# Two-layer cross-attention on eight cores: the second layer's scores in two row tiles of 64, its keys made earlier, its queries copied on chip

## The chip, the cores and the metric

The kernel runs on all 8 cores of one Trainium2 chip, each core working on one of the 8 batch entries with the same program. The metric is the device time of the slowest core in microseconds. A core has five engines that run side by side and meet only at semaphores: PE (TensorE, matmuls), DVE (VectorE), ACT (ScalarE), POOL (GpSimd) and SP (SyncE, which here only issues DMAs). ACT and POOL can issue DMAs too. Matmul results lie in PSUM, eight banks of 128 partitions by 512 fp32 values.

## The reference, cut to what matters

Two attention layers in a row, with an MLP between them:

```python
# layer one: 256 latents attend to 1601 context rows and to themselves, 16 heads of 16
q = latents @ q_w + q_b;  kv = concat([ctx, latents]) @ kv_w + kv_b
attn = softmax(where(mask, q.k / 16, -inf));  h = (attn @ v) @ out_w + out_b + latents
out = gelu(rmsnorm(h) @ w1 + b1) @ w2 + b2 + latents
# layer two: 256 rows attend to the 1601 context rows, 32 query heads on 8 key groups, depth 8
q = x @ Wq + bq;  k = ctx @ Wk + bk;  v = ctx @ Wv + bv
attn = softmax(q.k / sqrt(8) + mask);  x = (attn @ v) @ Wo + bo + x
y = (x - mean) / sqrt(var + eps) * gamma + beta
```

All of it is fp32. Mask entries of layer one that are zero drop a context row; a check of the masks at run time (the "flag") sends other mask patterns to a general path, which isn't run here. On the path that is timed, 705 keys count in layer one and 1601 in layer two.

## The kernel before, in words

**Precision.** Scores are made by bf16 matmuls that give fp32 accuracy: each fp32 operand is split into three bf16 pieces, and six products of pieces are stacked along the contraction. With depth 16 in layer one that is 6 x 16 = 96 rows, with depth 8 in layer two 6 x 8 = 48 rows. Two or three more rows hold ones on the key side and, on the query side, the negative row maximum in two bf16 pieces, so that the matmul subtracts the maximum by itself. All matmuls of layer two's scores use a stationary operand of 128 rows, of which the rest is zero.

**Jobs.** Work is cut in jobs of one group of 4 heads. Layer one has 8 jobs (4 groups for each of two blocks of 128 queries, `n` 0 to 7). Layer two has 10: groups 0 and 1 for each query block alone (`n` 8 to 11), then groups 2 to 7 for both blocks at once (`n` 12 to 17). The steps of a job:

- `scan`: PE makes scores with the queries as stationary operand (L2082), DVE takes the maximum of each row (L2349). In layer two, chunks of 512, 512 and 512 keys for each head and query block, and the last 65 keys of four heads in one bank.
- `max`, `turn`: DVE reduces the maxima and splits them (L2359 to L2363), PE turns them into rows (L2090), ACT copies them to SBUF (L2246), SP copies them on chip into the query tile (L1922).
- `fill`: PE makes the same scores again, turned, with 128 keys on the partitions and the maxima subtracted (L2102 in layer one, L2105 in layer two, 512 columns a bank); ACT takes the exponential into `probs` (L2258).
- `product`: PE multiplies with the values in four column tiles of 32 (L2126), for two blocks of keys in a row.
- `read`, `den`, `spread`, `proj`: ACT copies the sums, PE and DVE divide by the sum of the exponentials (L2135, L2370, L2142, L2379), PE projects (L2158, L2162).

**Banks.** Scans, fills and the small steps share a ring of 5 PSUM banks, 6 once layer one is through; `take` waits on PE for the last reader of the next bank.

**The order.** Every engine runs the same list `ORDER`, written by `order()` before the kernel is built: it has lanes of steps, keeps a clock for each engine, and places the step that could start first, with offsets in `FAVOUR`, `AHEAD` and `LEAD` (how many jobs scans may run ahead of fills). Within an engine the instructions run strictly in that order.

**Layer two's inputs.** Keys: `k1` projects (L2050), ACT and DVE split in three pieces (`pc_k1`), SP stores them in DRAM (L1941) and loads them back stacked (L1947), after the scores of layer one. Queries: after the MLP of a query block `q1` projects (L2200), ACT adds the bias (L2290), DVE makes the pieces (L2442 to L2448), SP stores six copies in DRAM (`store_q1`, L1956) and loads them stacked into `queries1` (`load_q1`, L1964), which POOL has zeroed (L1856). The MLP of query block 1 runs after that of block 0, beside this.

## Time and profile before

| | |
|---|---|
| time, median of 3 runs | 330.31 us (329.68 to 334.85) |
| profiled execution | 330.91 us, span of the slowest core 329.2 us |
| spans of the 8 cores | 321.2 to 329.2 us |
| PE busy | 267.3 us, 81% |
| DVE busy | 221.1 us, 67% |
| ACT busy | 168.7 us, 51% |
| POOL busy | 34.9 us, 11% |
| chain that ended last | PE 67%, DMA 15%, DVE 6%, SP's queue 4% |

A line of the profile names the engine, the line of kernel.py, the operation, and the tiles as out<-in; "x16" is a count of instructions, and times in brackets are idle time just before, with what ended it. PE is the matmuls, PEld the loading of their stationary operand; a fp32 matmul shows as two. Buffer numbers are left out of the names, so `s_queries` is the query tile of either layer. PE's durations overlap in a stream, as do those of DVE and ACT, so a pace is read from start to start.

### The profile page before, as it was taken

To read this page: it belongs to the slowest core of one execution; us is meant where nothing else is said; L and a number is where in the kernel's file an instruction comes from. 1 tells how busy PE (TensorE), PEld (TensorE's weight loads), DVE (VectorE), ACT (ScalarE), POOL (GpSimd) and SP (SyncE) were. 2 spreads that over 40 slices of the span, in tenths; PEclk is the share of its full clock that TensorE was granted. 3 is DMA by queue.
4 is the path that set the end of the run, shared out by engine and by line. 5 is a ranking of instruction groups with operands and counts; after the bars stand their busy time and mean duration, and the time that the engine had idled before them with its cause. 6 is when DMAs were issued, how large, how long until landed. Compare 5 with 4: busy or idle time off the path is not lost.

```text
span 329.2 us, 6723 instructions; the slowest of 8 cores (321.2 to 329.2 us)
## 1 busy us (share of the span) xinstructions
PE 267.3 (81%) x2611; PEld 150.2 (46%) x2611; DVE 221.1 (67%) x471; ACT 168.7 (51%) x337; POOL 34.9 (11%) x36
## 2 busy tenths in 40 slices
PE   7881619999898920395999999999999999999960
PEld 2560206777696910271454455434434444344440
DVE  6790826888258560269989999989997988921131
ACT  1510006786946040001578653776686676889830
POOL 8895000000020230010000000000000000000000
PEclk9798757999999995587999999999999999999996
DMA  7989693332001494304100000000000000000001
GB/s 170 258 179 187 128 191 105 94 135 66 4 16 18 106 106 62 50 1 83 16 2 1 2 2 2 1 2 2 2 0 2 3 0 2 0 2 3 0 4 39
DMA packets 15423, 16.87 MB, mean 51 GB/s; under 512 B 7767, under 2 KB 13800, under 8 KB 15144
## 3 DMA queue, kind: packets, MB, share of 16 engines
q1 hardware_dynamic: 15384, 16.37, 23.4%
q8 instruction: 23, 0.38, 0.5%
q14 instruction: 16, 0.13, 0.1%
HBM read 12.76 MB, written 3.53 MB: 49 GB/s over the span
## 4 chain that ended last, share of the span: by engine, by line
PE 67%; DMA 15%; DVE 6%; SPq 4%; issue 2%; ACT 2%; DVEq 0%; ACTq 0%
PE s_psum L2126 20%; PE s_psum L2082 16%; PE s_psum L2105 13%; DMA s_kp<-s_pc_k 6%; DVE s_m_parts L2349 4%; PE s_psum L2102 3%; DMA s_qp<-s_pc_q 3%; PE s_psum L2191 3%; DMA s_queries<-s_m_turned 2%; PE s_psum L2162 2%; DMA s_hT<-in_ctxT 2%; PE s_psum L2142 2%; SPq L1956 2%; DMA s_queries<-s_qp 1%; PE s_psum L2033 1%
## 5 line engine op out<-in xcount | busy, mean ns | idle before, releaser
L2349 DVE TENSOR_REDUCE s_m_parts<-s_psum 128x1 f32<-128x512 f32 (+3 forms) x272 | 155.4, 628 | 43.9 <-PE s_psum L2082 43.1
L2258 ACT ACTIVATE s_probs<-s_psum 128x512 f32<-128x512 f32 (+1 forms) x256 | 135.6, 599 | 53.7 <-PE s_psum L2105 42.8
L2082 PE MATMUL s_psum<-s_keys,s_queries 128*128 128x512 bf16 (+2 forms) x320 | 91.8, 346 | 36.0 <-DMA s_queries<-s_qp 20.5
L2126 PE MATMUL s_psum<-s_probs,s_values 128*32 128x128 f32 (+3 forms) x1424 | 74.2, 327 | 1.4 <-ACT s_probs L2258 1.0
L2105 PE MATMUL s_psum<-s_queries,s_keys 128*128 128x512 bf16 (+1 forms) x208 | 68.6, 382 | 0.3 <-DMA s_queries<-s_m_turned 0.3
L2082 PEld LDWEIGHTS s_psum<-s_keys,s_queries 128*128 128x128 bf16 x320 | 26.1, 100 | 73.9 <-DMA s_queries<-s_qp 21.1
L2126 PEld LDWEIGHTS s_psum<-s_probs,s_values 128*32 128x32 f32 (+1 forms) x1424 | 35.6, 109 | 33.0 <-ACT s_probs L2258 14.4
L2105 PEld LDWEIGHTS s_psum<-s_queries,s_keys 128*128 128x128 bf16 (+1 forms) x208 | 19.5, 100 | 20.5 <-issue 2.1
L2246 ACT CAST s_m_turned<-s_psum 8x128 bf16<-8x128 f32 (+1 forms) x18 | 4.4, 244 | 35.8 <-PE s_psum L2090 35.7
L2370 DVE RECIPROCAL s_inverse<-s_psum 128x4 f32<-128x4 f32 (+1 forms) x18 | 3.3, 183 | 28.6 <-PE s_psum L2135 28.5
L2102 PE MATMUL s_psum<-s_queries,s_keys 128*128 128x128 bf16 (+1 forms) x192 | 18.4, 227 | 1.6 <-DMA s_queries<-s_m_turned 1.4
L2102 PEld LDWEIGHTS s_psum<-s_queries,s_keys 128*128 128x128 bf16 (+1 forms) x192 | 13.5, 104 | 6.3 <-DMA s_queries<-s_m_turned 1.6
L2290 ACT ACTIVATE s_qf<-s_psum,s_b_q 128x128 f32<-128x128 f32 x4 | 1.3, 367 | 28.1 <-PE s_psum L2200 28.1
L2379 DVE TENSOR_TENSOR s_attended<-s_psum,s_out_T 128x128 f32<-128x128 f32 (+1 forms) x18 | 5.9, 330 | 6.9 <-PE s_psum L2142 6.9
L2033 PE MATMUL s_psum<-s_hT,s_w_qk 128*128 128x256 f32 (+2 forms) x24 | 8.7, 522 | 1.9 <-DMA s_hT<-in_ctxT 1.1
L2142 PE MATMUL s_psum<-s_ident,s_inverse_wide 128*128 128x128 f32 x48 | 9.0, 290 | 0.9 <-DVE s_inverse_wide L2373 0.9
L2191 PEld LDWEIGHTS s_psum<-s_hidden,s_w 128*128 128x128 f32 x64 | 9.3, 227 | 0.5 <-issue 0.3
L2191 PE MATMUL s_psum<-s_hidden,s_w 128*128 128x128 f32 x64 | 9.3, 311 | 0.0
L2162 PE MATMUL s_psum<-s_w_o,s_attended 128*128 128x256 f32 x32 | 8.9, 389 | 0.5 <-DVE s_attended L2379 0.5
L2264 ACT COPY s_out_T<-s_psum 128x128 f32<-128x128 f32 (+1 forms) x18 | 5.6, 309 | 7.1 <-PE s_psum L2126 6.8
L2142 PEld LDWEIGHTS s_psum<-s_ident,s_inverse_wide 128*128 128x128 f32 x48 | 7.2, 190 | 3.5 <-DVE s_inverse_wide L2373 1.8
L1860 POOL MEMSET s_w_o<- 128x2048 f32 x1 | 1.8, 1804 | 65.3 <-PE s_psum L2126 65.3
(113 smaller groups left out, 221.3 us busy)
## 6 DMA issues: line engine op xcount, KB each, us to landing
s_mask<-in_mask SPq DMA_DIRECT2D x2, 800.5 KB, 7.2
s_w_1q<-in_w_1q SPq DMA_DIRECT2D x2, 640.0 KB, 5.4
s_hT<-in_ctxT SPq DMA_DIRECT2D x1, 1152.0 KB, 12.3
s_keys<-s_kp SPq DMA_DIRECT2D x2, 528.8 KB, 6.1
s_w<-in_w SPq DMA_DIRECT2D x2, 512.0 KB, 5.0
s_queries<-s_qp SPq DMA_DIRECT2D x2, 384.0 KB, 7.8
s_queries<-s_qp SPq DMA_DIRECT2D x4, 192.0 KB, 4.5
s_keys<-s_kp SPq DMA_DIRECT2D x2, 352.5 KB, 7.2
```

Of the source, the lines that this page charges most:

```text
L1956: sp.dma_start(scratch["qp1"][o, c0:c0 + n, :, c].rearrange("c p q -> p c q"), pc_q1[:, o, piece_no:piece_no + 1, c].to_broadcast([P, n, P ...
L2033: last = mm(ps[:, 0:n], w_qk0[:, i, w0:w0 + P], hT[:, i, c0:c0 + n], start=(i == 0), stop=(i == HALVES - 1))
L2082: last = mm(ps[:, i * w:(i + 1) * w], q, k, start=True, stop=True)
L2102: last = mm(ps[0:r, j * P:(j + 1) * P], keys0[:, head, k0:k0 + r], queries0[:, head, job.q], start=True, stop=True)
L2105: last = mm(ps[0:r].rearrange("p (h q) -> p h q", q=job.NQ), keys1[:, job.G, k0:k0 + r], queries1[:, head:head + job.UNIT_HEADS, job.q], s ...
L2126: last = mm(out_ps[32 * j:32 * j + 32, 0:job.NQ], v, p, start=(kb == 0), stop=(kb == job.layer.NKB - 1))
L2142: last = mm(ps[:, qb * P:(qb + 1) * P], inverse_wide[:, n % 2, 4 * qb:4 * qb + 4].rearrange("p j r -> p (j r)"), ident[:], start=True, sto ...
L2162: last = mm(sum1_ps[:, qb * H:(qb + 1) * H], attended[:, n % 2, i * P:(i + 1) * P], w_o1[:, job.G], start=False, stop=(job.G == L1.NG - 1) ...
L2191: last = mm(ps[:, 0:P], w_2[:, f, o * P:(o + 1) * P], hidden[:, f * P:(f + 1) * P], start=(f == 0), stop=(f == NF - 1))
L2258: nc.scalar.activation(probs[0:r, unit % NPROB], bank(step)[0:r], ACT.Exp).then_inc(probs_ready, 1)
L2349: dve.tensor_reduce(largest, bank(step)[:, 0:len(heads) * w].rearrange("p (j k) -> p j k", k=w), AX.X, ALU.max)\
L2379: dve.tensor_tensor(attended[:, n % 2, c], bank(step)[:, c], out_T[:, n % 2, c], ALU.mult).then_inc(multiplied, 1)
```

## The change

- **Row tiles.** The scores of layer two use rows 0 to 63 or 64 to 127 of PE only. `queries1` holds half of the heads (32 x 256 queries become 16 x 256) on rows 0 to 49 and the other half on rows 64 to 113, `keys1` holds the keys twice. A scan or fill is now one of a pair (`r` or `part` 0 and 1) in two neighbouring banks, and PE takes both banks before the pair's first matmul. Layer two has 8 jobs of 26 scans and 26 fills: the jobs of groups 0 and 1 are joined into one per query block.
- **Keys.** `k1` is made behind the first projections. Its stores and loads are issued by POOL, after the keys of layer one have landed, and there are two loads of each piece.
- **Queries.** Stores, loads and the zeroing of `queries1` are gone. For each query block six DMAs on SP and six on ACT copy the pieces from `pc_q1` to their rows of `queries1`, SBUF to SBUF. Host-side, the columns of the weight are laid out to suit.
- **The rest.** `w_o1` has memory of its own, is zeroed after the values of layer two are made, and is loaded behind the copies of query block 0. The order of every engine is made anew with other offsets; the flag's matmul, copy and DMA stand at the end.

```diff
-JOBS += [Job(L1, G, [qb]) for qb in range(QB) for G in range(HALVED)]
-JOBS += [Job(L1, G, list(range(QB))) for G in range(HALVED, L1.NG)]
+JOBS += [Job(L1, [(G, qb) for G in range(HALVED)]) for qb in range(QB)]
+JOBS += [Job(L1, [(G, qb) for qb in range(QB)]) for G in range(HALVED, L1.NG)]
...
+            for s, jj in self.pairs():
+                self.SCANS += [(r, [(s, jj)], c * layer.CHUNK, layer.CHUNK, c) for c in range(whole) for r in range(2)]
+            self.SCANS += [(r, self.pairs(), whole * layer.CHUNK, rest, whole) for r in range(2)]
...
+            if paired(step):
+                time = max(time, bank_free[(used + 1) % ring()])
...
-LEAD = {1: 2.18, 2: 1.58}
+LEAD = {1: 2.12, 2: 1.33}
...
+        def spread_q1(eng, h, o):
+
+            q = slice(h * P, (h + 1) * P)
+            if h == 0:
+                eng.wait_ge(v0_done, L0.NKB)
+                eng.wait_ge(v1_done, V1_STEPS)
+                eng.wait_ge(split_read, 2 * len(SPLIT_NO))
+            for c, piece_no in enumerate(Q_PIECE):
+                if c == 0 or piece_no != Q_PIECE[c - 1]:
+                    eng.wait_ge(q1_step, 4 * h + (1, 3, 4)[piece_no])
+                row = 64 * o + L1.D * c
+                eng.dma_start(queries1[row:row + L1.D, :, q], pc_q1[:, o, piece_no, q]).then_inc(q1_in[h], 16)
...
+                    if kind == "store_k1":
+                        last = SPLIT_NO["k1", 1] + 1
+                        pool.wait_ge(split_step, 3 * last)
+                        pool.wait_ge(split_read, 2 * last)
+                        pool.wait_ge(first_in[HALVES - 1], 16 * 4)
+                        for half in range(2):
+                            pool.dma_start(scratch["kp1"][:, :, 2 * C1 * half:2 * C1 * (half + 1)].rearrange("c g k -> g c k"),
+                                         pc_k1[64 * half:64 * half + 64].rearrange("g c i k -> g c (i k)")).then_inc(k1_stored, 16)
+                    if kind == "load_k1":
+                        pool.wait_ge(k1_stored, 32)
+                        for r in range(2):
+                            for c0, n in RUNS:
+                                pool.dma_start(keys1[64 * r + L1.D * c0:64 * r + L1.D * (c0 + n)],
+                                             scratch["kp1"][0:n].rearrange("c (d g) k -> (c d) g k", g=L1.NG)).then_inc(k1_in, 16)
...
+                        if paired(step) and not second(step):
+                            take(("scan", n, s + 1))
+                        ps = bank(step) if second(step) else take(step)
...
+                                rows_of = slice(64 * r, 64 * r + Q1_ROWS)
+                                q, k = queries1[rows_of, 2 * G + j, qb * P:(qb + 1) * P], keys1[rows_of, G, k0:k0 + w]
...
-                            head = 4 * job.G + job.UNIT_HEADS * part
-                            last = mm(ps[0:r].rearrange("p (h q) -> p h q", q=job.NQ), keys1[:, job.G, k0:k0 + r],
-                                      queries1[:, head:head + job.UNIT_HEADS, job.q], start=True, stop=True)
+                            rows_of = slice(64 * part, 64 * part + Q1_ROWS + ones_rows)
+                            q = slice(job.qbs[0] * P, (job.qbs[-1] + 1) * P)
+                            for i, G in enumerate(job.groups):
+                                n_q = 512 // len(job.groups)
+                                last = mm(ps[0:r, i * n_q:(i + 1) * n_q].rearrange("p (h q) -> p h q", h=2), keys1[rows_of, G, k0:k0 + r],
+                                          queries1[rows_of, 2 * G:2 * G + 2, q], start=True, stop=True)
...
+                    if kind == "spread_q1":
+                        spread_q1(act, a[0], 1)
```

How the order moves, at three places. On SP, from the last turns of layer one (`s_m_turned`) to the queries of layer two, before: output weights (`s_w_o`), keys to DRAM and back (`s_kp`), queries to DRAM (`s_qp`) and back.

```order
L1922 DMA s_queries<-s_m_turned 1x4x128 x4
L1969 DMA s_w_o<-in_w_o 8x8x256 x4
L1941 DMA s_kp<-s_pc_k 64x3x802 x2
L1947 DMA s_keys<-s_kp 24x12832
L1947 DMA s_keys<-s_kp 16x12832
L1947 DMA s_keys<-s_kp 8x12832
L1956 DMA s_qp<-s_pc_q 128x3x128 x2
L1956 DMA s_qp<-s_pc_q 128x2x128 x2
L1956 DMA s_qp<-s_pc_q 128x128 x2
L1964 DMA s_queries<-s_qp 48x16x128 x2
L1935 DMA flag<-s_flag 1x1
```

And now:

```order
L1972 DMA s_queries<-s_m_turned 1x4x128 x4
L1844 DMA s_queries<-s_pc_q 8x16x128 x6
L1997 DMA s_w_o<-in_w_o 8x8x256 x4
L1844 DMA s_queries<-s_pc_q 8x16x128 x6
L1978 DMA s_queries<-s_m_turned 2x4x128 x16
L1991 DMA flag<-s_flag 1x1
```

Nothing stands between the last turn of layer one and the copies of the queries any more, and the flag's DMA has gone behind the last turn of layer two.

On PE, behind the first projections of the changed kernel (L2069 values of layer one, L2078 `k1`, L2116 scans of layer one):

```order
L2061 MATMUL s_psum<-s_hT,s_w_qk 128x352 x2
L2069 MATMUL s_psum<-s_w_v,s_hT 128x256 x6
L2078 MATMUL s_psum<-s_hT,s_w_v 64x401 x8
L2069 MATMUL s_psum<-s_w_v,s_hT 128x256 x2
L2116 MATMUL s_psum<-s_keys,s_queries 128x353
```

The `k1` matmuls stood behind the last projection of layer one before, and stand ahead of the first scan now.

On PE in a job of layer two with both query blocks, of the changed kernel (L2145 fill, L2116 scan, L2173 product, L2183 denominator, L2190 spread, L2211 projection):

```order
L2145 MATMUL s_psum<-s_queries,s_keys 128x512 x2
L2116 MATMUL s_psum<-s_keys,s_queries 128x512 x2
L2183 MATMUL s_psum<-s_pick,s_out_T 128x4 x2
L2145 MATMUL s_psum<-s_queries,s_keys 128x512 x2
L2116 MATMUL s_psum<-s_keys,s_queries 128x512 x2
L2173 MATMUL s_psum<-s_probs,s_values 32x256 x8
L2190 MATMUL s_psum<-s_ident,s_inverse_wide 128x128 x2
L2145 MATMUL s_psum<-s_queries,s_keys 128x512 x2
L2116 MATMUL s_psum<-s_keys,s_queries 128x512 x2
L2145 MATMUL s_psum<-s_queries,s_keys 128x512 x2
L2211 MATMUL s_psum<-s_w_o,s_attended 128x256 x2
L2116 MATMUL s_psum<-s_keys,s_queries 128x512 x2
```

Before, single scans and runs of one to four fills followed each other irregularly; now a pair of fills and a pair of scans alternate through all the job, with a block of products after every one or two of them.

## Rows read from the trace of the kernel before

**Rows 1.** Cores: span from first to last instruction, mean granted TensorE clock.

```profile
core 5: 329.2 us, clock 0.919
```

**Rows 2.** The page's 40 slices of 8.23 us, busy share in tenths.

```profile
PE   7881619999898920395999999999999999999960
DVE  6790826888258560269989999989997988921131
```

**Rows 3.** Windows: stretch, its length, busy us (instructions) by engine, PEclk, DMA share, GB/s.

```profile
20.00:40.00 20.00, 8.66 (x43) 4.97 (x41) 10.23 (x27) 0.26 (x1) 9.42 (x5) 0.83 0.73 157
...
80.00:90.00 10.00, 8.97 (x160) 6.89 (x159) 3.93 (x17) 8.40 (x18) 0.00 (x0) 1.00 0.02 4
...
124.00:137.00 13.00, 0.00 (x0) 0.00 (x0) 0.57 (x2) 0.00 (x0) 0.00 (x0) 0.50 0.49 69
...
146.00:160.00 14.00, 10.09 (x63) 3.58 (x65) 13.59 (x30) 4.80 (x11) 0.00 (x0) 0.88 0.34 57
...
160.00:289.60 129.60, 129.02 (x1279) 58.62 (x1279) 116.10 (x224) 86.93 (x177) 0.00 (x0) 1.00 0.01 2
...
160.00:289.60 129.60, 108.99 (x182) 1.00 0.01 2
...
289.60:318.90 29.30, 28.15 (x273) 14.11 (x271) 3.31 (x12) 23.28 (x47) 0.00 (x0) 1.00 0.01 2
```

**Rows 4.** Chain that ended last, 96 to 150 us: start, us, what.

```profile
100.77 2.85 PE s_psum L2050 x16
...
109.61 1.73 PE s_psum L2060 x16
...
118.11 3.05 SPq L1956
...
121.22 10.61 DMA s_qp<-s_pc_q
...
132.57 4.73 DMA s_queries<-s_qp
...
137.34 1.46 PE s_psum L2082 x3
```

**Rows 5.** Timeline around the first block's queries: start, us, engine line op tiles.

```profile
112.99 0.29 DVE L2442 CAST s_pc_q<-s_qf 128x256 bf16<-128x256 f32 x1 [1.18 <-ACT s_qf L2290]
113.02 3.74 PE L2181 MATMUL s_psum<-s_normed,s_w_1q 128*128 128x128 f32 x32
...
114.11 0.43 DVE L2448 TENSOR_TENSOR s_pc_q<-s_q_rest,s_pc_q 128x256 bf16<-128x256 f32 x1
...
123.83 0.69 DVE L2431 SCALAR_TENSOR_TENSOR s_hidden<-s_cubic,s_up 128x512 f32<-128x512 f32 x1 [0.70 <-ACT s_cubic L2285]
...
147.42 2.93 SPq L1956 DMA_DIRECT2D s_qp<-s_pc_q  x6
```

**Rows 6.** Chain that ended last, in order of time, around 41 us.

```profile
41.03 8.18 DMA s_queries<-s_m_turned
```

**Rows 7.** Timeline of the last layer-two jobs: maxima and exponentials.

```profile
284.61 4.28 DVE L2349 TENSOR_REDUCE s_m_parts<-s_psum 128x1 f32<-128x512 f32 x7
...
289.14 0.43 DVE L2349 TENSOR_REDUCE s_m_parts<-s_psum 128x4 f32<-128x260 f32 x1 [0.26 <-PE s_psum L2082]
...
306.26 7.00 ACT L2258 ACTIVATE s_probs<-s_psum 128x512 f32<-128x512 f32 x14 [1.33 <-PE s_psum L2105]
```

**Rows 8.** Timeline of the last job on PE: fills (L2105) and products (L2126).

```profile
305.85 1.03 PE L2105 MATMUL s_psum<-s_queries,s_keys 128*128 128x512 bf16 x4
...
307.81 1.04 PE L2105 MATMUL s_psum<-s_queries,s_keys 128*128 128x512 bf16 x4
...
308.77 1.07 PE L2126 MATMUL s_psum<-s_probs,s_values 128*32 128x256 f32 x16
...
312.30 2.37 PE L2126 MATMUL s_psum<-s_probs,s_values 128*32 128x256 f32 x40
```

**Rows 9.** Timeline: the last projection.

```profile
317.92 1.13 PE L2162 MATMUL s_psum<-s_w_o,s_attended 128*128 128x256 f32 x4 [0.52 <-DVE s_attended L2379]
```

More of the change, by code:

```diff
@@ L44, with __init__ @@
 class Job:
[L47 to L55 removed]
+    def __init__(self, layer, streams):
+        self.layer, self.streams = layer, streams
+        self.groups = sorted({G for G, _ in streams})
+        self.qbs = sorted({qb for _, qb in streams})
+        self.split = len(self.groups) > 1
+        self.NQ = P * len(streams)
+        self.NJQ = 4 * len(streams)
+        self.KB_UNITS = len(streams)
         self.UNITS = self.KB_UNITS * layer.NKB
@@ L99, with paired, second @@
 IN_RING = {"q0", "k0", "k1", "v0", "v1", "scan", "turn", "fill", "den", "spread", "mean", "up", "down", "q1", "flag"}
+def paired(step):
+    return step[0] in ("scan", "fill") and JOBS[step[1]].layer is L1
 def follows(step):
     return step[0] == "product" and step[2] % 2 == 1
+def second(step):
+    return paired(step) and step[2] % 2 == 1
 def parts(step):
@@ L117, in parts @@
         _, heads, _, w, _ = job.SCANS[a[1]]
-        return [("pe", columns(len(heads) * w)), ("dve", 0.07 + len(heads) * w / 960)]
+        return [("pe", 0.01 if second(step) else columns(len(heads) * w)), ("dve", 0.07 + len(heads) * w / 960)]
     if kind == "turn":
@@ L121, in parts @@
     if kind == "fill":
-        return [("pe", columns(512)), ("act", 0.48)]
+        return [("pe", 0.01 if second(step) else columns(512)), ("act", 0.48)]
     if kind == "product":
@@ L148, in needs @@
         if kind == "scan":
-            there = [("k0", job.G // 2, 1)] if first else [("load_q1", qb) for qb in job.qbs] + [("load_k1",)]
-            return [(x, TO_STACK[job.G // 2] if first else 3.4) for x in there] + ([(("max", n - M_RING), 0)] if n >= M_RING else [])
+            there = [("k0", job.groups[0] // 2, 1)] if first else [("spread_q1", qb) for qb in job.qbs] + [("load_k1",)]
+            return [(x, TO_STACK[job.groups[0] // 2] if first else 3.4) for x in there] + ([(("max", n - M_RING), 0)] if n >= M_RING else [])
         if kind == "max":
@@ L166, in needs @@
             return [(("den", n), 0)]
-        return [(("spread", n), 0)] + ([] if first else [(("load_w",), 3.0)]) + ([(("row", qb - 1), 0) for qb in job.qbs if qb] if first else [(("residual", QB - 1 if n >= N0 + HALVED else 0), 0)])
+        return [(("spread", n), 0)] + ([] if first else [(("load_w",), 3.0)]) + ([(("row", qb - 1), 0) for qb in job.qbs if qb] if first else [(("residual", job.qbs[-1]), 0)])
     h = a[0] if a else 0
@@ L232, in order @@
         time, lane = min(((time, lane) for time, lane in ready if time is not None), key=lambda x: x[0] - favour(x[1][0]))
-        while True:
-            step = lane.pop(0)
+        began = time
+        run = [lane.pop(0) for _ in range(1 + paired(lane[0]))]
+        while run[-1][0] == "product" and lane and follows(lane[0]):
+            run.append(lane.pop(0))
+        for step in run:
             placed += [step] + also.get(step, [])
+            time = began
             for engine, duration in parts(step):
@@ L2149, in _ @@
                             pe.wait_ge(in_w_o0, 16 * 4)
-                        if n and n < N0 and job.G == 0:
+                        if n and n < N0 and job.groups[0] == 0:
                             pe.wait_ge(row_done, job.qbs[0])
```

193 lines of the change are left out of this document (89 added, 104 removed).

## The prediction

> **What bounds the kernel now.** I read the spans of the cores first: the slowest core takes 329.2 us [rows 1], so the views below are of that core. The profiled execution took 330.91 us, 1.7 us more than its span, and stands 0.6 us above the median of the runs shown (330.31). My sum is made against the 330.91.
>
> The page's 40 slices [rows 2] show three stages. The first 14 (up to 115 us) hold the projections, layer one and the MLP of the first 128 queries. In the next three PE shows 2, 0 and 3 tenths: the trace has 0.00 us of PE work in 124 to 137 us [rows 3]. From 137.3 us on layer two runs, with PE at 9 tenths to the end and VectorE at 7 to 9 up to the 35th slice. There PE was busy for 129.0 of 129.6 us, while VectorE worked 116.1 us and ScalarE 86.9 us. In this stretch lie 182 of the 208 maxima of layer two [rows 3], which is seven of its eight full jobs (a full job is 26 maxima and 26 exponentials: two query blocks of one group). So a job takes 18.5 us, and VectorE needs 116.1 / 7 = 16.6 us of it. The last stretch, 289.6 to 318.9, has hardly any VectorE work: it is the backlog of exponentials and products.
>
> The idle gap is a chain [rows 4]: the first block's layer-two queries are ready at 114.5 [rows 5], six stores to DRAM are issued until 121.2, their landing takes 10.6 us, and the load back 4.7 us. The first matmul of layer two starts at 137.3.
>
> **The change, part by part.**
>
> *Queries copied on chip (first start of layer two).* Removed: the store leg, its 10.6 us landing, and the load leg. Added: 12 copies per query block, six on SP's queue and six on ScalarE's. The first three of each queue may start at the first piece (113.3), two after the second, one after the fourth (114.5) [rows 5]. An issue takes 2.93 / 6 = 0.49 us on SP when nothing is in its way. ScalarE's issue has no row; SP's issues bound it, 0.49 us here and up to 3.05 us for one held up behind the key loads [rows 4]; I take 0.49, since the key loads are gone from there. So the last issue ends near 116.3. The 12 copies are 1536 rows of 256 bytes, as many and as long as in the old load of both halves, which landed in 4.7 us [rows 4]. On the old time base layer two could start at 121.0. The costs for the queues: ScalarE holds the MLP's squares of block 1 back by up to 3 us, and the MLP of block 1 (113.0 to 124.5 [rows 5]) no longer lies in the gap but runs into the first scans.
>
> *Layer-two keys made early.* k1's projection (2.85 us) leaves the path in front of the MLP's last matmuls, and one block of v1 (1.73 us) no longer stands between "down" and the query projection [rows 4]. Of the latter I count 1.1 us, since the query projection also waits for x1. That is -3.9 us together. Where it goes, behind the first projections, PE, ScalarE and VectorE wait for the keys of layer one to land, so I cost it at nothing; without that cover it is 2.85 us on PE and two splits on VectorE. Against it: the first "turn" now stands on PE behind the first scan that needs the second half of the keys. Before, its row copy, from 41.0 on, took 8.2 us [rows 6] because it shared the engines with the key loads; now it is issued some 7 us later, when they have landed. Bounds are 0 and +3 us for the first fill; I take +1.5. The stores and loads of k1 (0.6 MB and twice 0.6 MB) now run on Pool's queue from about 49 us, beside the mask and MLP weights. They have 70 us until layer two needs them. As delay of those other transfers I take +0.5 (0 to +3). Pool's issue costs have no row; Pool has nothing else due there but the small biases of the MLP's end. The zeroing of the queries is gone from Pool; the output weights are zeroed there and loaded on SP behind block 0's copies, at no cost, since the first projection of layer two, a job later, is the first to need them. First scan of layer two: 121.0 - 3.9 + 1.5 + 0.5 = **119 us** (117 to 124).
>
> *First job.* 24 maxima at a pitch of 0.61 us (7 in 4.28) and two of 0.43 [rows 7] are 15.5 us. What is left of the MLP of block 1, its query pieces and the first maximum's chain add 4.5 us of VectorE. PE comes out of its pause at the lower clock (0.50 granted in the gap, 0.88 in 146 to 160 [rows 3]), which I price at 2 us of waits. Together 22 us.
>
> *Two row tiles (seven jobs).* Every scan and fill of layer two becomes one of a pair on rows 0 to 63 and 64 to 127, so PE's columns for scores halve if the two really run together. The number of maxima and exponentials and their sizes stay. Four fills take 0.96 us from start to start, 0.24 each, and two key blocks of products 1.0 us [rows 8]. A job on PE: 25.5 pairs x 0.24 = 6.1, products 6.5, turn, denominator, spread and projection about 2; 14.6 us, against 20.7 with single ones. So PE stops being the bound, and VectorE's 16.6 us is the floor. But PE now takes two of six banks at a time, in the strict order fill pair, scan pair. Where products follow, there is a loop: fill to exponential 0.41 us (305.85 to 306.26), two exponentials 1.1, release about 0.2, scan pair 0.25, products 1.0, then the next fill: 2.96 us per two steps, 6.5 x 2.96 = 19.2 us a job. The order has a scan pair ready in part of these places, so I take **18.3 us**, between 16.6 and 19.2 and nearest to the 18.5 that the trace shows with the same three engines at work. Seven jobs: 128 us (116 to 136).
>
> Here a rule can be held against the rows. A block of products for five key blocks takes 2.30 us, 0.46 each, so one for two should take 0.92 and takes 1.00 [rows 8]: about 0.08 us go with entering and leaving the 32-column form. The Trainium skill (TensorEngine Tiling (Array Packing), Key Properties) says that changing the tiling mode drains the engine. By it the change adds some eight switches a job, around the turn, denominator, spread and projection; with the row's 0.08 that is 0.64 us of PE a job. On the path it would give 4.5 us more; I keep my sum, since PE has 3.7 us to spare in a job.
>
> *Tail.* After the last scan 36 exponentials are left (10 of the last job but one and 26 of the last; before it was 42). Their pitch is 0.50 us (14 in 7.00) [rows 7], PE needs 0.75 us for a pair and its products, so ScalarE sets 18 us, and 0.6 us for the hand-over. From the last exponential (313.3) to the end of the last projection (319.0) it is 5.7 us [rows 7, 9]. From there to the end of the span 10.2 us, and the flag's matmul and copy, now ahead of the statistics, add 0.5.
>
> **Sum:** 119 + 22 + 128 + 18.6 + 5.7 + 10.7 = 304.0; with the 1.7 us outside the span 305.7, so **306 us**, 7% below before.
>
> **The rivals.**
>
> 1. *The bank loop binds* (chance 0.2). For it: PE's in-order products of 1.0 us stand between the banks' release and their reuse, and six banks hold only three pairs. Against it: the order alternates pairs. Price: 19.2 to 20.4 us a job, 6 to 15 us more, 312 to 321.
>
> 2. *VectorE runs without gaps* (0.15). For it: its own row shows 116.1 of 129.6 us already. Price: 16.6 to 17.0 us a job, 9 to 12 us less, 294 to 297.
>
> 3. *The pairs do not run together* (0.1): the change does not do what it says. No row of before has row tiles; the products' four column tiles do run together, since 16 matmuls of 256 columns in fp32 take 1.0 us, while the same 4096 columns at the fills' pace (2048 in 0.96) would take 1.9. Then PE needs 20.7 us a job or more, and the loop grows to 3.4 us per two steps, 22.1: 17 to 27 us more, 323 to 333.
>
> 4. *Slower: TensorE's clock falls* (0.05). Place: the seven jobs, where PE would be at work for only 14.6 of 18.3 us. Against it: in 80 to 90 us the clock is 1.00 at 8.97 us of work in 10. For it: in 20 to 40 us it is 0.83 with 8.66 of 20, and in 146 to 160 it is 0.88 with 10.1 of 14 [rows 3], though that begins after the gap. Below 14.6 / 18.3 = 0.80 it decides the job; from a clock of 0.67 on the kernel is slower than before (21.8 us a job). At the lower level, 1.2 GHz, a job takes 29 us and the kernel 306 + 7 x 10.9 = 382. The Trainium skill has such a rule (TensorE: Matmul & The Clock Gate, A second HAM failure mode: psum-queue depth-cycling): waits for banks between groups of matmuls let the clock fall and rise again.
>
> 5. *The early transfers hold up layer one, or k1 comes late on Pool's queue* (0.05). Place: row copies of the maxima at 50 to 100 us, the first scan of layer two. It loses what the gap gives back: 320 to 335.
>
> **How the numbers follow.** My case has 0.45 and its own range is 300 to 311. With rivals 1 and 2 it holds 0.8, so the range goes from 295 to 321: all of rival 1, nearly all of rival 2, and neither of the cases above. What a measurement of this kernel can tell from no change is about 2%, 323.7 us and 336.9 us. Faster: my case, rivals 1 and 2, and part of 3 and 5: 0.84. Within 2%: most of rivals 3 and 5, 0.09. Slower: rival 4 and the ends of 3 and 5, 0.07.
>
> **What the profile after would show.** The first matmul of layer two at 117 to 124 us; query copies that land within 5 us; PE's busy share of layer two at 7 to 8 tenths with a clock of 1.00; maxima at a pitch of 0.61 us with VectorE at 9 tenths until about 269; 18.3 us per job; ScalarE full in the last 20 us. Pairs that start together show as two matmuls of one start time; pairs a full matmul apart are rival 3. I am wrong if the jobs take over 20 us, if the clock is below 1.00 after the first job, or if the first scan comes after 125.

## The result and the profile after

The changed kernel takes 335.49 us (median of 4 runs, 334.38 to 337.09) where the kernel before took 330.19 in the same session (4 runs, 329.68 to 334.85). The ratio is 1.016, with a 95% interval of 1.012 to 1.020. Run again on another chip it was 1.009 (1.004 to 1.015). So the change costs one to two per cent, where 7% less was forecast. In some executions a kernel runs some per cent longer with the cores of a die at a lower granted clock; the ratios here and below leave those executions out, while medians and ranges in us hold all of them. The profiled execution took 336.33 us, 1.8 more than the span of its slowest core, and is set against my sum of 305.7.

The span and clock of that core, which answer to [rows 1], and the page's slices of 8.36 us, which answer to [rows 2]:

```profile
core 4: 334.5 us, clock 0.858
```
```profile
PE   6990659800999999649359889898989899898850
...
PEclk9996755965699999677855999999999999999975
DMA  6989769996422000240300000000000000000001
```

The pause of TensorE before layer two (slices 15 to 17 of before) has shrunk, but a new one stands in slices 9 and 10, in the middle of layer one, where the kernel before was at 9 tenths. The chain that ended last shows what it waits for (start, us, what):

```profile
61.31 0.26 ACT s_m_turned L2295
...
61.59 0.57 SPq L1972
62.16 0.04 issue
62.20 20.67 DMA s_queries<-s_m_turned
82.87 0.05 issue
82.92 0.61 PE s_psum L2139 x4
```

One copy of 1 KB, a row of maxima written into the queries, takes 20.67 us; the fills of its job stand behind it. The waits put 17.5 us on TensorE at one place (total, times, longest):

```profile
PE s_psum L2139 <- DMA s_queries<-s_m_turned: 17.5, 1, 17.5
```

The DMA issues show what else was on the way (KB each, median us to landing), and Pool's timeline when it was issued:

```profile
s_mask<-in_mask SPq DMA_DIRECT2D x2, 800.5 KB, 6.9
s_w_1q<-in_w_1q SPq DMA_DIRECT2D x2, 640.0 KB, 15.0
s_keys<-s_kp POOLq DMA_DIRECT2D x2, 601.5 KB, 16.5
...
s_keys<-s_kp POOLq DMA_DIRECT2D x2, 401.0 KB, 20.4
...
s_keys<-s_kp POOLq DMA_DIRECT2D x2, 200.5 KB, 24.3
```
```profile
46.48 1.51 POOL L1896 DMA_DIRECT2D s_kp<-s_pc_k  x2 [17.12 <-DMA s_keys<-s_kp]
53.30 3.05 POOL L1902 DMA_DIRECT2D s_keys<-s_kp  x6 [5.30 <-DMA s_kp<-s_pc_k]
```

The six loads of layer two's keys were issued from 53.30 on and landed after 16 to 24 us. They carry 2 x (601.5 + 401.0 + 200.5) KB = 2.4 MB. The maximum's copy was issued at 62.2, in the middle of them, and landed with them.

Layer two's jobs take the time that the forecast gave them. Windows of 20 us (length, busy us by engine, PEclk), against [rows 3]:

```profile
240.00:260.00 20.00, 18.25 (x199) 7.24 (x196) 18.42 (x36) 15.11 (x31) 0.00 (x0) 1.00 0.01 2
...
300.00:320.00 20.00, 17.64 (x209) 7.36 (x201) 0.92 (x3) 18.30 (x39) 0.00 (x0) 1.00 0.01 2
320.00:334.00 14.00, 3.14 (x13) 1.92 (x12) 3.89 (x14) 1.27 (x3) 0.00 (x0) 0.55 0.09 25
```

TensorE, VectorE and ScalarE are at 0.91, 0.92 and 0.76 while jobs run, at clock 1.00, and ScalarE is full (18.30 of 20) at the end. The final maximum of each job dates the jobs (VectorE's timeline; the first, the second and the last of eight):

```profile
168.53 0.18 DVE L2409 TENSOR_REDUCE s_m_all<-s_m_parts 128x8 f32<-128x32 f32 x1
...
188.07 0.19 DVE L2409 TENSOR_REDUCE s_m_all<-s_m_parts 128x8 f32<-128x32 f32 x1
...
299.29 0.19 DVE L2409 TENSOR_REDUCE s_m_all<-s_m_parts 128x8 f32<-128x32 f32 x1
```

From the second to the last it is (299.29 - 188.07) / 6 = 18.54 us a job.

### The profile page after: what moved, and what is told of

It reads as the page before. It is cut to its first block, busy times and chain, and to the rows that moved or that the text cites. A ratio compares the mean times of both kernels' runs of the same rounds, so it can differ in the third digit from the quotient of the medians.

```text
span 334.5 us, 6991 instructions; the slowest of 8 cores (323.5 to 334.5 us)
## 1 busy us (share of the span) xinstructions
PE 253.3 (76%) x2661; PEld 146.0 (44%) x2661; DVE 220.4 (66%) x459; ACT 168.7 (50%) x333; POOL 35.8 (11%) x43
## 3 DMA queue, kind: packets, MB, share of 16 engines
q1 hardware_dynamic: 10020, 13.34, 18.3%
## 4 chain that ended last, share of the span: by engine, by line
PE 59%; DMA 17%; DVE 8%; ACT 7%; issue 5%; SPq 2%; DVEq 0%; ACTq 0%
PE s_psum L2173 14%; PE s_psum L2116 10%; PE s_psum L2145 8%; DMA s_queries<-s_m_turned 6%; ACT s_probs L2307 5%; DMA s_kp<-s_pc_k 5%; DVE s_m_parts L2399 4%; PE s_psum L2166 4%; PE s_psum L2139 4%; PE s_psum L2230 3%; PE s_psum L2211 3%; PE s_psum L2240 3%; DMA s_keys<-s_kp 3%; PE s_psum L2190 2%; DMA s_hT<-in_ctxT 2%
## 5 line engine op out<-in xcount | busy, mean ns | idle before, releaser
L2116 PE MATMUL s_psum<-s_keys,s_queries 48*128 48x512 bf16 (+2 forms) x320 | 62.3, 363 | 30.8 <-DMA s_keys<-s_kp 14.8
L2173 PE MATMUL s_psum<-s_probs,s_values 128*32 128x256 f32 (+3 forms) x1040 | 58.1, 351 | 1.5 <-ACT s_probs L2307 1.5
L2145 PE MATMUL s_psum<-s_queries,s_keys 50*128 50x512 bf16 (+3 forms) x260 | 41.3, 355 | 8.1 <-ACT s_probs L2307 4.2
L2116 PEld LDWEIGHTS s_psum<-s_keys,s_queries 48*128 48x128 bf16 (+1 forms) x320 | 18.7, 99 | 56.1 <-DVE s_m_parts L2399 16.3
L2173 PEld LDWEIGHTS s_psum<-s_probs,s_values 128*32 128x32 f32 (+1 forms) x1040 | 27.6, 112 | 25.3 <-issue 12.3
L2139 PE MATMUL s_psum<-s_queries,s_keys 128*128 128x128 bf16 (+1 forms) x192 | 20.1, 238 | 18.1 <-DMA s_queries<-s_m_turned 17.5
L2145 PEld LDWEIGHTS s_psum<-s_queries,s_keys 50*128 50x128 bf16 (+1 forms) x260 | 11.6, 97 | 31.9 <-DVE s_m_parts L2399 16.3
L2139 PEld LDWEIGHTS s_psum<-s_queries,s_keys 128*128 128x128 bf16 (+1 forms) x192 | 15.4, 114 | 22.5 <-DMA s_queries<-s_m_turned 17.8
L2166 PE MATMUL s_psum<-s_probs,s_values 128*32 128x128 f32 (+1 forms) x384 | 15.4, 289 | 0.0
L2230 PE MATMUL s_psum<-s_normed,s_w_1q 128*128 128x128 f32 x64 | 10.6, 339 | 3.0 <-DVE s_normed L2460 3.0
L1914 POOL TENSOR_SCALAR s_x_o<-s_x,s_columns 128x128 f32<-128x128 f32 x4 | 2.4, 602 | 93.8 <-DVE s_x L2487 93.8
L2230 PEld LDWEIGHTS s_psum<-s_normed,s_w_1q 128*128 128x128 f32 x64 | 10.1, 251 | 3.4 <-DVE s_normed L2460 3.2
L2211 PE MATMUL s_psum<-s_w_o,s_attended 128*128 128x256 f32 x32 | 10.0, 439 | 0.5 <-DVE s_attended L2431 0.5
L2190 PE MATMUL s_psum<-s_ident,s_inverse_wide 128*128 128x128 f32 x48 | 9.5, 307 | 0.9 <-DVE s_inverse_wide L2425 0.9
## 6 DMA issues: line engine op xcount, KB each, us to landing
s_keys<-s_kp POOLq DMA_DIRECT2D x2, 601.5 KB, 16.5
s_keys<-s_kp POOLq DMA_DIRECT2D x2, 401.0 KB, 20.4
```

What stands on the lines that cost most here:

```text
L2116: last = mm(ps[:, i * w:(i + 1) * w], q, k, start=True, stop=True)
L2139: last = mm(ps[0:r, j * P:(j + 1) * P], keys0[:, head, k0:k0 + r], queries0[:, head, qb * P:(qb + 1) * P], start=True, stop=True)
L2145: last = mm(ps[0:r, i * n_q:(i + 1) * n_q].rearrange("p (h q) -> p h q", h=2), keys1[rows_of, G, k0:k0 + r], queries1[rows_of, 2 * G:2 * G ...
L2166: last = mm(out_ps[32 * j:32 * j + 32, 0:P], values0[0:r, kb, 4 * G + j], probs[0:r, unit % NPROB, j * P:(j + 1) * P], start=start, stop=stop)
L2173: last = mm(out_ps[32 * j:32 * j + 32, i * n_q:(i + 1) * n_q], values1[0:r, kb, G], probs[0:r, (unit + j // 2) % NPROB, c:c + n_q], start= ...
L2190: last = mm(ps[:, qb * P:(qb + 1) * P], inverse_wide[:, n % 2, 4 * qb:4 * qb + 4].rearrange("p j r -> p (j r)"), ident[:], start=True, sto ...
```

## The experiments

All times are medians with their range in brackets, and a ratio is to the kernel before on the same chip, with a 95% interval where one is given. Comparisons between the groups of runs go across chips.

### Whose queue, which bytes, which moment

Four kernels ran on one chip, where before took 335.51 (331.33 to 339.21).

**The key copies on SP's queue**, at the same place in time.

```diff
-                    if kind == "store_k1":
+                    if step == ("turn", 1):
...
-                            pool.dma_start(scratch["kp1"][:, :, 2 * C1 * half:2 * C1 * (half + 1)].rearrange("c g k -> g c k"),
+                            sp.dma_start(scratch["kp1"][:, :, 2 * C1 * half:2 * C1 * (half + 1)].rearrange("c g k -> g c k"),
...
-                    if kind == "load_k1":
+                    if step == ("turn", 2):
...
-                                pool.dma_start(keys1[64 * r + L1.D * c0:64 * r + L1.D * (c0 + n)],
+                                sp.dma_start(keys1[64 * r + L1.D * c0:64 * r + L1.D * (c0 + n)],
```

> The changed kernel, but layer two's key pieces are stored and loaded by SP's queue instead of Pool's, at the same place in time: the store ahead of the second turn of layer one, the six loads ahead of the third. Same bytes. Theory (the 20.67 us of one 1 KB copy of the maxima comes from Pool's own kind of queue: large copies issued there hold back small ones of SP's queue): the copies of the maxima land within 5 us, TensorE's gap of 17.5 us in layer one goes, 335.5 - 17 = 318 us, up to 320 with SP's extra issues of 0.6 us each. Rival (volume: 1.8 MB beside 1.6 MB of masks, whatever queue moves it): the gap stays within 5 us of what it was, 331 to 336 us.

Measured 343.90 (339.83 to 347.32), 1.023. The same copy of a maximum, in the chain of this kernel:

```profile
60.61 28.59 DMA s_queries<-s_m_turned
```

It is held longer than with Pool's queue, TensorE waits 25.9 us for it, and the time lies outside both ranges expected. So taking the loads off Pool's queue doesn't help, and the first theory's forecast fails. Here, though, the copy stands behind the loads on one queue; no run put the loads on ScalarE's queue, so whether Pool's queue holds a copy of another queue longer than ScalarE's would is not shown. (The bytes in this expectation and in that of the halved loads are too low: the loads are 2.4 MB, not 1.2, and the store 0.6.)

**The key copies after layer one's last turn**, still on Pool's queue.

```diff
-                        pool.wait_ge(first_in[HALVES - 1], 16 * 4)
+                        pool.wait_ge(m_read, 8)
```

> The changed kernel, with the store and loads of layer two's keys still on Pool's queue, but held until layer one's last maxima have been turned (near 105 us) instead of until the first stacks are in (46 us). Theory and volume rival agree that the gap of 17.5 us in layer one goes: 335.5 - 17.5 = 318 us if the keys land before the queries' second half needs them; keys need some 31 us from the store's issue (46.5 to 78 in the changed kernel), so they would be there near 135 and the first scan of layer two could wait a few us: 318 to 324. If it stays at 335 neither is right and the gap's cause is another copy, or the time lost there comes back later.

Measured 320.73 (319.78 to 325.86), 0.961. The pause in layer one is gone. But the loads now meet the queries' copies. Those are all issued from 114.17 to 118.7; the last key load lands at 126.84, and the first scan starts only at 132.32:

```profile
95.23 2.56 POOL s_keys L1902 x5
97.78 29.06 DMA s_keys<-s_kp
126.84 5.48 issue
132.32 1.47 PE s_psum L2116 x6
```

The keys are there 5.5 us before the scan, so the scan waits for its queries. The DMA queues in 118 to 124 and in 124 to 132 us (packets, MB, share; q0 is Pool's, q1 SP's with some output weights, q10 ScalarE's):

```profile
q0 software_dynamic: 25, 0.28, 39.4%
```
```profile
q1 hardware_dynamic: 999, 0.37, 39.3%
q10 hardware_dynamic: 816, 0.20, 22.0%
q0 software_dynamic: 8, 0.00, 0.3%
```

Until 124 us not one packet of the queries' copies has moved, though all are issued; they move when the loads are through. It is the fault of layer one again, with other victims. The same 2.4 MB, with no masks beside them, still need 29 us.

**No key copies at all.** Layer two's keys keep their initial content, so this kernel leaves out what it must do.

```diff
-                    if kind == "store_k1":
...
-                    if kind == "load_k1":
...
-                            pe.wait_ge(k1_in, 16 * 2 * len(RUNS))
+                            pe.wait_ge(made, MADE["keys1"])
```

> The changed kernel without the store and the loads of layer two's key pieces: layer two's keys keep their initial content, the rest is done as before, so this prices the copies alone. Every theory in which the copies cause the gap expects 335.5 - 17.5 = 318 us (316 to 320). If the gap of layer one has another cause (the two mask loads, the order of TensorE's work), 333 to 336.

Measured 315.75 (314.83 to 329.03), 0.947 (0.932 to 0.963). That prices the copies where they stood: 1.009 to 1.016 less 0.947, some 6 to 7% or 21 to 23 us.

**Half of the loads.** Rows 64 to 127 of the keys are left out.

```diff
-                        for r in range(2):
+                        for r in range(1):
```

> The changed kernel with only the first three of Pool's six key loads (rows 0 to 63); rows 64 to 127 of the keys keep their initial content. Half of 1.2 MB is loaded. If the gap grows with the bytes that Pool's queue has in flight it halves: 335.5 - 9 = 327 us (324 to 330). If it comes from the kind of queue whatever the volume, 333 to 336. If the masks' 1.6 MB set it, 333 to 336 as well, and the copy of the maxima still lands after them.

Measured 328.17 (326.29 to 330.95), 0.981. The chain has

```profile
61.45 13.45 DMA s_queries<-s_m_turned
```

and TensorE's longest wait for it is 10.3 us. The hold shrinks with the loads in flight: 20.67 with six loads of 2.4 MB, 13.45 with three of 1.2.

### A wait that aims one step too early

Three kernels built on each other, and one taken from the second. Before took 332.14 here (331.02 to 335.57).

**Store early, loads late.**

```diff
                         pool.wait_ge(k1_stored, 32)
+                        pool.wait_ge(m_read, 8)
```

> The changed kernel with Pool's store of layer two's keys where it is (46 us) and only its six loads held until layer one's last maxima have been turned (88 us). Theory (bytes of the key loads in flight hold the copies of the maxima): the store alone, 0.6 MB landing in 5 us, harms nothing; the loads take 29 to 31 us as in the run with both late, so they land near 119, ahead of the first scan at 128: the time of the kernel without the copies, 0.947 of before, 314 to 318 us. Rival (late loads beside the weights and the queries' first block cost as much as they did with the store late too): 0.956 of before, 320 us.

Measured 326.65 (326.48 to 328.84), 0.986 (0.981 to 0.991): slower than with the store late too, against both expectations. The chain and the timeline of PE show why:

```profile
93.81 11.96 DMA s_queries<-s_m_turned
```
```profile
105.81 1.46 PE L2140 MATMUL s_psum<-s_queries,s_keys 128*128 128x128 bf16 x12 [8.64 <-DMA s_queries<-s_m_turned]
```

The event that lets Pool go (the last maximum has been turned) is the one that lets SP issue that maximum's own copy. In the run with both late, the 5 us of the store had kept them apart by luck. It is the cleanest sight of the mechanism, since nothing else is on the way. The DMA packets between 90 and 106 us, and the queues (packets, MB, share of the 16 engines):

```profile
DMA packets 120, 1.13 MB, mean 71 GB/s; under 512 B 76, under 2 KB 76, under 8 KB 76
q0 software_dynamic: 104, 1.13, 63.2%
q1 hardware_dynamic: 16, 0.00, 0.2%
```

q0 is Pool's queue with the loads, q1 SP's, whose 16 packets are those of the last maximum's two copies. The one in the chain takes 12 us. The other 44 packets, of 8 KB and more, are the loads': 1.13 MB / 44 = 25.7 KB, one row of a load, and 0.632 x 16 x 16 us / 44 = 3.7 us each.

**And five steps moved in TensorE's order.**

```diff
+for steps, ahead_of in (([("v0", 4), ("v0", 5), ("v1", 0)], ("scan", 0, 0)),
+                        ([("max", 0), ("turn", 0)], ("scan", 1, 3))):
+    ORDER = [step for step in ORDER if step not in steps]
+    place = ORDER.index(ahead_of)
+    ORDER[place:place] = steps
```

> The run with late loads, with five steps of TensorE's order moved: two value blocks of layer one and the first of layer two ahead of layer one's first scan, where TensorE waits 9.2 us for the first keys anyway; and the first maximum and its turn ahead of the second job's fourth scan, as before the change. Theory: the first scores for the exponentials start at 49.3 instead of 53.9 us, and TensorE has no gap behind them in layer one, so 4.6 us go: 310 to 312 us, 0.933 of before. Rival (the first copy of the maxima lands behind the second half's keys near 49 and the rest of layer one is bound elsewhere): 0 to 2 us go.

Measured 324.00 (322.99 to 329.67), 0.981 (0.972 to 0.989). The sign is right, but 4.6 us were expected, and at 2.7 us between medians whose ranges overlap the size isn't settled.

**And the flag between the layers.**

```diff
+        ([("flag",)], ("residual", 1)),
```

> The run before this one (late loads and the five moved steps), with the step that makes the flag moved from behind the last projection to before the second half's residual, between the layers, where it was before the change. At the end it takes one matmul and one VectorE operation out of the chain, 0.5 us; between the layers it adds as much. Expected: 0 to -0.5 us; if ScalarE or VectorE wait for something there, up to +1.

Measured 325.36 (323.60 to 334.15), 0.978 (0.972 to 0.984): no difference from the run before it.

**Both streams of a pair in the same rows**, on the kernel with moved steps. Half of the scores are then those of other heads.

```diff
-                                rows_of = slice(64 * r, 64 * r + Q1_ROWS)
+                                rows_of = slice(0, Q1_ROWS)
-                            rows_of = slice(64 * part, 64 * part + Q1_ROWS + ones_rows)
+                            rows_of = slice(0, Q1_ROWS + ones_rows)
```

> The run with late loads and moved steps, but the second stream of each pair of layer two's scans and fills reads rows 0 to 47 (0 to 49) of queries and keys instead of rows 64 and up: the same number of matmuls with the same columns, both streams in the same rows of the array. Rows 64 and up go unused, so half of the scores are those of other heads. If the two streams of a pair run at the same time only because they are in different rows, each job gets 12 scan pairs and 9 fill pairs of 512 columns more on TensorE, 21 x 0.213 = 4.5 us at the full clock, 36 us over eight jobs, less the 1.8 us per job that TensorE is idle now: 330 to 347 us. If the pairs' gain comes from elsewhere (fewer columns, the ring taken two at a time), the time stays within 3 us of the run with moved steps.

Measured 443.58 (442.01 to 450.12), 1.331. A pair of fills in the changed kernel at clock 1.00, and a pair here at 0.99 (PE's timelines, one fence for each):

```profile
242.39 0.39 PE L2145 MATMUL s_psum<-s_queries,s_keys 50*128 50x512 bf16 x2
```
```profile
241.99 0.59 PE L2153 MATMUL s_psum<-s_queries,s_keys 50*128 50x512 bf16 x2
```

From start to start of the next matmul it is 0.23 us (242.39 to 242.62) for a pair in two row tiles, what a single stream of 512 took before (0.24 [rows 8]), and 0.44 (241.99 to 242.43) for a pair in the same rows. At clock 0.50 it is 0.61 us for a pair in two row tiles (the kernel with the loads after the last copy, at 127.95) and 1.03 for one in the same rows (here, at 300.51). So the pairs run together because of their rows, and rival 3 is out. That the loss is 120 us, and not the 6 to 23 of the expectation, goes with the clock (core 1):

```profile
240.00:250.00 10.00, 9.70 (x81) 3.83 (x84) 8.28 (x16) 7.05 (x14) 0.00 (x0) 0.99 0.01 2
250.00:260.00 10.00, 10.00 (x36) 3.94 (x32) 4.67 (x9) 3.25 (x6) 0.00 (x0) 0.50 0.00 0
```

The granted clock goes to its lower level, 1.2 GHz, near 250 us and stays there on this core until the end, with TensorE hardly ever idle before and after. The eight cores have mean clocks of 0.66 to 0.77 and spans of 385 to 440 us, the lowest clocks with the longest spans.

### The corrected kernel, and how the bytes are spread

Three kernels on one chip, before 332.32 (328.80 to 339.68). The first two hold the five moved steps as well.

**Loads after the last copy has landed.**

```diff
-                        pool.wait_ge(m_read, 8)
+                        pool.wait_ge(m_in[(N0 - 1) % M_RING], 32 * (N0 // M_RING))
```

> The run with late loads and moved steps, but Pool waits with the loads until the last copy of layer one's maxima has landed, not only until its source has been written. In the run with late loads this copy (issued at the same moment as the loads) took 12 us. Theory (a small copy that is issued while the key loads are in flight lands only with them): it lands in 2 to 3 us, TensorE's 10 us gap near 92 us goes, the loads take 29 us from 91 and are in by 121, ahead of the first scan; 0.98 of before - 9 us: 312 to 316 us, 0.94 to 0.95. Rival (loads this late hold up layer two's queries or the first scan instead): 318 to 324 us, with a wait for the keys or for the queries' copies of over 3 us.

Measured 314.49 (313.92 to 325.85), **0.949 (0.940 to 0.959)**: it leaves nothing out and beats both kernels. Against the kernel with moved steps (0.981) only the event that the loads wait for is another. The last copy is issued at 83.97, Pool's loads follow its landing, and TensorE waits for copies of maxima only once, for 0.2 us. The timelines of SP, Pool and PE:

```profile
83.97 1.19 SPq L1980 DMA_DIRECT2D s_queries<-s_m_turned  x2
...
86.74 3.05 POOL L1910 DMA_DIRECT2D s_keys<-s_kp  x6 [38.33 <-DMA s_queries<-s_m_turned]
...
111.19 7.48 SPq L1851 DMA_DIRECT2D s_queries<-s_pc_q  x6
...
121.89 0.82 PE L2124 MATMUL s_psum<-s_keys,s_queries 48*128 48x512 bf16 x6 [3.89 <-issue]
```

The tail of the loads still meets the queries' copies: Pool's queue moved 0.33 MB in 108 to 124 us.

**Early again, one load at a time.**

```diff
+                                if r or c0:
+                                    pool.wait_ge(k1_in, 16 * (len(RUNS) * r + RUNS.index((c0, n))))
                                 pool.dma_start(keys1[64 * r + L1.D * c0:64 * r + L1.D * (c0 + n)],
```

> The changed kernel with the moved steps and with Pool's six key loads early (from 53 us), but each issued only when the one before has landed: the same 2.4 MB over some 45 us, one load in flight at a time. Theory (what holds the copy is what is in flight when it is issued): no copy of the maxima takes over 9 us; between a turn and its first scores in layer one lie some 6 us of other work, so each costs 0 to 3 us: 312 to 320 us. Rival (the bytes count, however they are spread): the waits for the copies add up to the same 17 us, 328 to 334 us.

Measured 322.29 (320.34 to 337.07), 0.970 (0.962 to 0.978). No copy on the chain takes over 5.7 us, and TensorE waits for them less than half of what it did:

```profile
65.15 5.67 DMA s_queries<-s_m_turned
```
```profile
PE s_psum L2148 <- DMA s_queries<-s_m_turned: 7.7, 6, 2.6
```

The same bytes in the same stage, with one load in flight instead of six; the five moved steps are in it too, and were worth some 2.7 us. Each of the six waits is within the 0 to 3 us expected, but the time is 2 us over the range.

**The changed kernel again**, on the same chip.

> The changed kernel itself, on the chip of the two runs beside it, so that they can be compared with it directly: 1.016 of before, with the 17 to 20 us copy of a layer-one maximum in its profile. If it is at or below 1.00 here, the comparisons across chips do not hold.

Measured 336.07 (332.28 to 347.93), 1.009 (1.004 to 1.015). Its chain has the copy once more, 20.83 us from 61.23.

**The same bytes in wider loads.** The keys get pieces in wrong rows. Before took 332.98 (328.95 to 335.71).

```diff
-                            for c0, n in RUNS:
-                                pool.dma_start(keys1[64 * r + L1.D * c0:64 * r + L1.D * (c0 + n)],
-                                             scratch["kp1"][0:n].rearrange("c (d g) k -> (c d) g k", g=L1.NG)).then_inc(k1_in, 16)
+                            for half in range(2):
+                                pool.dma_start(keys1[64 * r:64 * r + Q1_ROWS, 4 * half:4 * half + 4],
+                                               scratch["kp1"].rearrange("c (d g) k -> (c d) g k", g=4)).then_inc(k1_in, 16)
```

> The changed kernel with Pool's six key loads (24, 16 and 8 rows each, 2.41 MB) replaced at the same place by four of 48 rows each (2.46 MB, from the same scratch, 12.8 KB a row instead of 25.7); the keys get pieces in the wrong rows, all else is as it is. Where the six alone need 17 to 21 us from issue to landing (2.4 MB at 112 GB/s), while the masks' 1.6 MB need 5 to 7: if that is since each writes few rows, the four land in 8 to 12 us beside the masks, the copy of the second job's maximum in under 12 instead of 20.7, and the time falls by 6 to 10 us, to 0.98 to 0.99 of before. If the bytes alone set it, landing (16 to 24 us), hold (18 to 21 us) and time (1.01 of before) stay.

Measured 327.83 (325.43 to 329.79), 0.990 (0.984 to 0.997). The issues and the chain:

```profile
s_keys<-s_kp POOLq DMA_DIRECT2D x4, 601.5 KB, 15.2
```
```profile
62.48 12.60 DMA s_queries<-s_m_turned
```

The median to landing is 15.2 us, where the changed kernel's loads took 16.5, 20.4 and 24.3, and the hold is 12.60 instead of 20.67, with as many bytes. So bytes alone don't set it; their form counts for about 8 us. But landing and hold both stayed above what was expected of wider loads (8 to 12 us, and under 12). The kernel changes three things at once, the rows of a load, the number of loads, and the bytes of a row (12.8 KB instead of 25.7), and does not tell them apart. The Trainium skill (DMA: Bandwidth & Descriptors, "Why a DMA increments its semaphore by 16 and not by 1") says that a DMA is spread over the largest number of engines, up to 16, that divides the slowest dimension of both its sides, and that on trn2 some copies from GpSimd's queue instead give each engine a sixteenth of the partitions, rounded up. By either, loads of 24 and 8 rows leave engines out and one of 48 rows can use all. The trace agrees in sign; no view here shows a single engine.

## Why the prediction was wrong

By its own steps, on the changed kernel's profile (core 4):

- **"As delay of those other transfers I take +0.5 (0 to +3)": the step that failed.** It measured 17.5 us of TensorE's wait, and the run without the copies was 6 to 7% faster. I counted whether the transfers have time enough (they had) and not whom they pass. The victims are copies of 1 KB with a job's work behind each, and in layer one there is one about every 6 to 7 us. My rows had a warning: the copy at 41.0 took 8.2 us "because it shared the engines with the key loads" [rows 6]. I used that row as a gain for turn 0 and not as the price of new key loads beside turns 1 to 7. The amount was wrong too: I wrote "twice 0.6 MB" for loads of twice 1.2 MB.
- **"First fill +1.5 (0 to +3)": mis-sized, outside its bounds.** The first fill stands at 53.87 against 49.26 before, +4.6 (medians of the eight cores: 53.5 and 48.1). The place was right, but ahead of it, around the late turn, stand three value blocks at the lower clock (0.50 granted), two of layer one in 3.78 us and one of layer two in 3.68, which my sum put at nothing. PE's timeline, the fourth row being the first fill:

```profile
46.29 0.27 PE L2124 MATMUL s_psum<-s_ident_b,s_m_pieces 128*8 128x128 bf16 x1
46.49 3.78 PE L2069 MATMUL s_psum<-s_w_v,s_hT 128*128 128x256 f32 x8
...
50.40 3.68 PE L2088 MATMUL s_psum<-s_w_v,s_hT 128*128 128x64 f32 x16
53.87 0.63 PE L2139 MATMUL s_psum<-s_queries,s_keys 128*128 128x128 bf16 x4
```

In the kernel with the moved steps and the loads after the last copy it stood at 48.19.

- **Query copies: right in kind, 3.6 us short.** Between the last piece and the first scan I had 121.0 - 114.5 = 6.5 us; it measured 10.1 (136.50 to 146.63). Six issues took 4.07 us on SP and 5.19 on ScalarE, not 2.9:

```profile
136.07 0.43 DVE L2500 TENSOR_TENSOR s_pc_q<-s_q_rest,s_pc_q 128x256 bf16<-128x256 f32 x1
136.70 4.07 SPq L1844 DMA_DIRECT2D s_queries<-s_pc_q  x6
136.70 5.19 ACTq L1844 DMA_DIRECT2D s_queries<-s_pc_q  x6
...
146.63 0.61 PE L2116 MATMUL s_psum<-s_keys,s_queries 48*128 48x512 bf16 x4 [1.87 <-issue]
```

The first scan thus comes at 146.6 instead of 119, 27.6 us late: 17.5 (the copy), 3.1 (the first fill's 4.6 less my 1.5), 3.6 (the query copies), and 3.4 left over. I read the rest as TensorE's work after the pause at the lower clock (0.54 granted in 82 to 90 us; four fills take 0.61 us at 82.92, and 0.39 at 90.02), but no run priced it alone. The run with the loads after the last copy checks this sum: there the last query piece is ready at 110.98, and my terms without the two delays (114.5 - 3.9) give 110.6.
- **First job, 22 us:** 21.9 (146.63 to 168.53). **Seven jobs, 128 us:** 130.8 (to 299.29). The first of them took 19.5, since the second block's queries are waited for, and six took 18.54, against my 18.3. **Tail, 18.6 + 5.7 + 10.7:** 19.1, 5.7 and 10.3. Of rivals 1, 2 and 4 there is no sign in this kernel. One price of TensorE was off: with single matmuls I gave a job 20.7 us, where before, with single ones, took 18.5, so rival 3's price and the gain for the row tiles stood on too high a sum.
- **Rival 5** named the mechanism ("the early transfers hold up layer one") and its price, 320 to 335, and got 0.05. Its place in the sum and its place among the rivals contradicted each other: at +0.5 to +3 it could never have reached 320. A rival whose mechanism shows in a row already should have been worked out from that row.
- **Signs I had named.** The sign "wrong if the first scan comes after 125" came true. Of the signs for layer two one missed: TensorE's busy share was 0.91 and 0.88 of two windows, not 7 to 8 tenths. Clock, job time and a full ScalarE at the end came as said.

With its key loads out of layer one's way and five steps moved, the change gains 5% (0.949), of the 7% forecast. In that kernel's span of 311.7 us the first scan is at 121.9, 15.4 us earlier than before; from there to the end it takes 189.8 us where before took 191.9. So nearly all of the gain is the shorter pause. The 2 us beside it are not faster jobs: from the first scan to the last final maximum it takes 154.9 us (121.89 to 276.78) where before took 152.3 (137.34 to 289.60), with the MLP of block 1 now inside that time, and from there to the end 34.9 where before took 39.6, with 36 exponentials left and not 42. No run has the rest of the change with single matmuls of 128 rows, so what the row tiles bring is not shown. Against my sum of 304.0 this kernel is 7.7 us long: 2.9 at the first scan, 5.6 in the seven jobs (133.6 us; two of them took 20 and 21), less 0.8 in the first job and the tail.

## What to carry to other kernels

Before a bulk transfer is moved to where there is "time enough", list every small copy that will be issued while it is in flight, and what stands behind each; the price can be most of the bulk's remaining landing time (20.67 us in one run, 12 in another), not its share of bandwidth. After moving the bulk, make the list again: moved behind layer one, it met the queries' copies. A wait that orders the two must be on the small copy's landing, not on the event that also releases its issue. If the bulk must go early, send it one piece at a time (waits of 7.7 us in all instead of 17.5); more and shorter rows a load helped too, in a run that did not tell the two apart.

## What the runs showed of the hardware

- A copy of 1 KB on SP's queue took 12 us with nothing but Pool's loads in flight, and 28.59 us behind the same loads on its own queue. The Trainium skill (DMA: Bandwidth & Descriptors, "Queues, rings and completion order") says that each engine takes turns between the queues, a packet at a time. With the loads' packets at 3.7 us each, the 12 us are some three turns, and fit it. The run with the key copies after the last turn does not fit it alone: there no packet of the queries' copies moved before 124 us, 10 us after the first was issued, while Pool's went on. What holds them is open.
- TensorE's granted clock fell to 0.50 with the engine busy 10.00 of 10 us, when its scans and fills had 48 and 50 rows one after another. Before the change it was busy 129.02 of 129.6 us with 128-row matmuls at 1.00 [rows 3]. It was busy 9.70 of the 10 us before the fall, and one kernel doesn't give the cause. For this kernel it meant a loss of 120 us, far more than the columns.
- The issue of a 32 KB copy on chip takes 0.68 us on SP and 0.87 on ScalarE when both issue at once (4.07 / 6 and 5.19 / 6), where six stores had taken 0.49 each [rows 5]. With Pool's loads in flight it took SP 1.25 us in one kernel (7.48 / 6) and 0.69 in another (4.12 / 6, the key copies after the last turn), so the loads alone don't explain the 1.25; its cause is open.
